# Half-width FFN blocks with three row tiles kept in SBUF, FFN passes among the attention rows, and the band built earlier

**Profiler page.** How to read it: one execution, slowest core, us unless ns; L and a number is a source line. 1 busy time by engine, 2 the same in 40 slices (tenths; PEclk the granted TensorE clock), 3 DMA queues, 4 the chain that set the end, 5 groups by cost and what they waited for, 6 DMA issues and landing times.

```text
span 1679.4 us, 19444 instructions; the slowest of 8 cores (1652.4 to 1679.4 us)
## 1 busy us (share of the span) xinstructions
PE 1292.3 (77%) x7008; PEld 666.2 (40%) x7008; DVE 870.8 (52%) x1114; ACT 182.4 (11%) x385; POOL 80.9 (5%) x128
## 2 busy tenths in 40 slices
PE   0215977949769598694974965666699999999999
PEld 0213433415434254242532533444444444444444
DVE  5776233435263343534344374554567777767840
ACT  1222000000000000000000003454600000000000
POOL 1111000000000000000000000000000000000000
PEclk9657998969879799797987987676799999999999
DMA  8468999999989999999999975435377767777741
GB/s 229 169 232 196 215 207 211 225 212 220 210 235 222 211 208 222 223 208 207 209 208 208 219 229 177 168 134 201 109 243 237 226 219 237 225 225 234 225 157 57
DMA packets 91086, 344.66 MB, mean 205 GB/s; under 512 B 9840, under 2 KB 22256, under 8 KB 67440
## 3 DMA queue, kind: packets, MB, share of 16 engines
q1 hardware_dynamic: 53696, 236.20, 46.0%
q0 software_dynamic: 14256, 70.42, 26.2%
q10 hardware_dynamic: 23040, 36.79, 5.9%
HBM read 360.24 MB, written 53.56 MB: 246 GB/s over the span
## 4 chain that ended last, share of the span: by engine, by line
DMA 49%; PE 30%; DVE 10%; issue 7%; ACT 2%; SPq 1%; DVEq 0%; ACTq 0%
PE ps L368 27%; DMA q<-qT 24%; DMA x1d<-xt 8%; DMA sz<-zeT 6%; DMA rows<-xp 4%; DMA rows<-x1d 3%; DVE W L562 3%; DMA x2d<-rows 2%; DVE qf L554 2%; DVE bn L524 2%; DVE h L537 1%; PE ps L359 1%; DVE rows L645 1%; DMA amd<-ams 1%; ACT junk L481 1%
## 5 line engine op out<-in xcount | busy, mean ns | idle before, releaser
L368 PE MATMUL ps<-W,hT 128*128 128x512 bf16 x4096 | 931.1, 385 | 152.9 <-DVE W L562 151.3
L368 PEld LDWEIGHTS ps<-W,hT 128*128 128x128 bf16 x4096 | 401.5, 99 | 659.3 <-issue 193.4
L554 DVE TENSOR_TENSOR qf<-q,sz 128x1024 f32<-128x1024 int32 x256 | 302.0, 1221 | 560.8 <-DMA q<-qT 489.1
L562 DVE TENSOR_TENSOR W<-qf,sz 128x1024 bf16<-128x1024 f32 x256 | 301.3, 1219 | 0.0
L348 PE MATMUL tp<-ident_bf,h 128*128 128x128 bf16 x768 | 85.7, 294 | 170.9 <-DVE h L537 106.5
L394 PE MATMUL pb<-w2s,w1s 128*128 128x276 bf16 (+2 forms) x1472 | 188.1, 288 | 27.3 <-DVE ams L597 14.6
L394 PEld LDWEIGHTS pb<-w2s,w1s 128*128 128x128 bf16 x1472 | 129.0, 99 | 87.0 <-issue 29.6
L348 PEld LDWEIGHTS tp<-ident_bf,h 128*128 128x128 bf16 x768 | 73.5, 144 | 183.2 <-issue 180.0
L464 ACT ACTIVATE junk<-xt 128x512 bf16<-128x512 f32 x64 | 40.3, 630 | 804.4 <-DVE xt L572 804.4
L653 DVE SCALAR_TENSOR_TENSOR xt<-ps,xt 128x512 f32<-128x512 f32 x64 | 44.1, 689 | 81.1 <-PE ps L368 80.7
L418 PE MATMUL ps<-am,hT 128*128 128x261 bf16 (+1 forms) x480 | 73.0, 304 | 0.0
(11 more groups left out here) (33 smaller groups left out, 206.7 us busy)
## 6 DMA issues: line engine op xcount, KB each, us to landing
q<-qT SPq DMA_DIRECT2D x128, 1024.0 KB, 9.4
w2s<-w POOLq DMA_DIRECT2D x32, 1104.0 KB, 18.5
w1s<-w POOLq DMA_DIRECT2D x64, 512.0 KB, 17.7
rows<-xp SPq DMA_DIRECT2D x8, 2048.0 KB, 8.7
xt<-xn SPq DMA_DIRECT2D x64, 256.0 KB, 12.9
x1d<-xt ACTq DMA_DIRECT2D x64, 256.0 KB, 12.6
rows<-x1d SPq DMA_DIRECT2D x8, 2048.0 KB, 8.5
x2d<-rows SPq DMA_DIRECT2D x8, 2048.0 KB, 6.7
```

The lines of the kernel that those rows point to most:

```text
L368: ins = t.matmul(ps[n % 4][:], hT_v[:, c, j * 128:(j + 1) * 128], W[:, slot * 512:(slot + 1) * 512], start=False, stop=(c == NC - 1))
L554: v.tensor_tensor(qf[:, o:o + 1024].rearrange("p (c t) -> p c t", t=512), q[:, o:o + 1024].rearrange("p (c t) -> p c t", t=512), sc.to_bro ...
L562: v.tensor_tensor(W[:, slot * 512:(slot + 2) * 512].rearrange("p (c t) -> p c t", t=512), qf[:, o:o + 1024].rearrange("p (c t) -> p c t", ...
```

**Starting point.**

| what | value |
|---|---|
| time, median of 3 runs | 1684.05 us (1676.68 to 1733.51) |
| the profiled execution: time, span of the core shown | 1681.0 us, 1679.4 us |
| PE, DVE, ACT busy | 1292.3, 870.8, 182.4 us |
| queue q0 (GpSimd's, `w1` and `w2`) | 70.42 MB, 26.2% of 16 engines' span |
| queue q1 (SyncE's, `q`, `x` and others) | 236.20 MB, 46.0% |
| chain that ended last | DMA 49%, PE 30%, DVE 10% |
| one dequantizing multiply, one add (DVE, 128x1024) | 1221 ns, 1219 ns |

**Computes.**

```python
def ffn(x):                                # weight 4096 x 4096, 4-bit values held as int32
    w = (qweight * scales + scaled_zeros).reshape(O, I)
    return einsum('bsi,oi->bso', x, w) + bias

def attn(x):
    a = einsum('ds,td->st', w1, w2) * sparse_mask   # the mask is a narrow band
    return gelu(einsum('bds,st->bdt', x, a) + b2, approximate=False)

x = x + 0.5 * ffn(layernorm(x))            # x: 8192 x 4096 float32
x = x + attn(layernorm(x))
x = x + 0.5 * ffn(layernorm(x))
```

**Patch.** Three of the eight row tiles of `x` (`KEPT`) stay in SBUF from the first layernorm to the first attention rows; the other five go through `x1d` in DRAM as before. The first FFN works in 16 blocks of 256 outputs, 128 passes of 33 matmuls of 256 columns, with pieces of 1 KB in each row of `x` and `x1d`. Three blocks of the band are computed among the first transposes and the other 29 after every third pass, to pass 87; `w1` has two half buffers and `w2` three. The band is loaded back when pass 124 is reached. The weights of the last two blocks of the first FFN stay in `W`, and one pass of the second FFN with them follows every attention row. The other 56 passes use `W` and a second buffer, `Y`, in turn; `Y` lies on the place of the band in SBUF. GELU now writes PSUM in place, and ScalarE copies the transposed rows of the attention.

```diff
+NBLK = 16
+F1_PASSES = NBLK * NJ
+F2_PASSES = 8 * NJ
+F1_UNITS = 4 * NBLK
+KEPT = 3
+LEFT = NJ - KEPT
+XT = 8
+B_EARLY = 3
+def b_after(S):
+    return (S - B_EARLY + 1) * 3
+B_AT = {b_after(S): S for S in range(B_EARLY, 32)}
...
+    lnrow, _ = at("lnrow", 2 * D, F32, 4, W_at)
+    h1, _ = at("h1", 2 * D, BF16, 2, q_at)
+    qf, _ = at("qf", 2 * 2048, F32, 4, q_at)
+    am, _ = at("am", 32 * WIN, BF16, 2, region)
+    h2, _ = at("h2", D, BF16, 2, region + 25216)
+    h3, _ = at("h3", D, BF16, 2, xt_at)
     hT2, _ = at("hT2", 2 * D, BF16, 2, q_at)
+    Y, _ = at("Y", 64 * 256, BF16, 2, region)
...
+    def x1_tile(n):
+        b, j = n // NJ, n % NJ
+        if j < KEPT:
+            return row(j, b * 256, b * 256 + 256)
+        m = left_index(n) % XT
+        return xt[:, m * 256:m * 256 + 256]
+    def pair_of(i):
+        p = i // NJ
+        return 7 if p == 0 else p - 1
...
+                    if n == 124:
+                        sp.wait_ge(b_pe, 64)
+                        sp.wait_ge(am_st[0], 16 * 16)
+                        sp.wait_ge(am_st[1], 16 * 16)
+                        for h in range(4):
+                            sp.dma_start(
+                                out=am[:, h * 8 * WIN:(h + 1) * 8 * WIN].rearrange(
+                                    "p (s t) -> p s t", t=WIN),
+                                in_=amd[h * 8:(h + 1) * 8].rearrange("s p t -> p s t"),
+                            ).then_inc(am_ld[h], 16)
+                for i in range(XT):
+                    sp.wait_ge(x1_st[i], 16 * LEFT * NBLK // XT)
+                sp.wait_ge(dq_ok, 2 * F1_UNITS)
...
                 for j in range(NJ):
+                    if j < LEFT:
+                        sp.wait_ge(a_ev, 8 * (j + 1))
+                        sp.dma_start(out=x2d[j, :, 0:3584], in_=row(j, 0, 3584)
+                                     ).then_inc(row_st[j % 3], 16)
                         sp.wait_ge(h_ok[2], j + 1)
                         sp.wait_ge(sq3, 8 * (j + 1))
+                        sp.wait_ge(row_st[j % 3], 16 * (j // 3 + 1))
+                        sp.wait_ge(yk_st[j % 3], 16 * (j // 3 + 1))
+                        sp.dma_start(out=row(j), in_=x1d[j + 3]).then_inc(row_ld[j % 3], 16)
+                load_q(F1_UNITS)
+                load_q(F1_UNITS + 1)
...
+                def load_w2(T, h):
+                    if T >= 3:
+                        g.wait_ge(b_pe, 2 * (T - 2) + h + 1)
+                    o = (T % 3) * NC * SLOT + h * 16 * SLOT
+                    g.dma_start(out=w2s[:, o:o + 16 * SLOT],
+                                in_=w2[T, h]).then_inc(w2_ld[2 * (T % 3) + h], 16)
+                def load_w1(S, h):
+                    if S >= 1:
+                        g.wait_ge(b_pe, 2 * (S - 1) + h + 1)
+                    g.dma_start(out=w1s[:, h * 2048:h * 2048 + 2048],
+                                in_=w1[2 * S + h]).then_inc(w1_ld[h], 16)
+                def load_b(S):
+                    for h in range(2):
+                        if 3 <= S + 1 < 32:
+                            load_w2(S + 1, h)
+                        load_w1(S, h)
...
+                def f1_pass(n):
+                    b, j = n // NJ, n % NJ
+                    if n >= 4:
                         t.wait_ge(f_ev, n - 3)
+                    out = ps[n % 4][:, 0:256]
+                    t.matmul(out, sel[:, (b // 2) * 128:(b // 2) * 128 + 128],
+                             bias[:, (b % 2) * 256:(b % 2) * 256 + 256], start=True, stop=False)
                     for c in range(NC):
+                        if b == 0 and c % 8 == 0:
+                            t.wait_ge(tr_ev[0], 4 * j + c // 8 + 1)
+                        if j == 0 and c % 4 == 0:
+                            t.wait_ge(dq_ok, 8 * b + c // 4 + 1)
+                        ins = t.matmul(out, hT_v[:, c, j * 128:(j + 1) * 128],
+                                       XY[0][:, b % 2, c, :], start=False, stop=(c == NC - 1))
+                    ins.then_inc(f_pe, 1)
+                def f2_pass(i):
+                    p, j, P = i // NJ, i % NJ, pair_of(i)
+                    if p == 0:
+                        t.wait_ge(f_ev, F1_PASSES + i)
+                        bank = ps[3]
+                    else:
+                        if i < NJ + 3:
+                            t.wait_ge(a_ev, 64)
+                        elif i == NJ + 3:
+                            t.wait_ge(f_ev, F1_PASSES + NJ)
+                        else:
+                            t.wait_ge(f_ev, F1_PASSES + i - 3)
+                        bank = ps[i % 4]
+                    t.matmul(bank[:], sel[:, P * 128:P * 128 + 128], bias[:], start=True, stop=False)
+                    for c in range(NC):
+                        if p == 0 and c % 8 == 0:
+                            t.wait_ge(tr_ev[2], 4 * j + c // 8 + 1)
+                        if p >= 1 and j == 0 and c % 4 == 0:
+                            U = F1_UNITS + 8 * (p - 1) + 2 * (c // 8) + 1
+                            t.wait_ge(dq_ok, 2 * U + (c % 8) // 4 + 1)
+                        ins = t.matmul(bank[:].rearrange("p (h t) -> p h t", t=256),
+                                       hT_v[:, c, j * 128:(j + 1) * 128],
+                                       XY[p % 2][:, :, c, :], start=False, stop=(c == NC - 1))
                     ins.then_inc(f_pe, 1)
                 def b_block(S):
                     if S >= 2:
+                        t.wait_ge(b_ev, 3 * (S - 1))
                     T0, T1 = max(S - 1, 0), min(S + 1, 31)
+                    m = T1 - T0 + 1
+                    out = pb[S % 2][:, 0:m * SLOT].rearrange("p (s t) -> p s t", t=SLOT)
+                    for h in range(2):
+                        for T in range(T0, T1 + 1):
+                            t.wait_ge(w2_ld[2 * (T % 3) + h], 16 * (T // 3 + 1))
+                        t.wait_ge(w1_ld[h], 16 * (S + 1))
+                        for e in range(16):
+                            c = 16 * h + e
                             ins = t.matmul(
+                                out, w1s[:, h * 2048 + e * 128:h * 2048 + e * 128 + 128],
+                                w2_v[:, 0:m, c, :], start=(c == 0), stop=(c == NC - 1))
+                        ins.then_inc(b_pe, 1)
...
+                        bank = apb[m % 5]
+                        if m >= 5:
+                            t.wait_ge(a_ev, m - 4)
+                        elif m < 3:
+                            t.wait_ge(f_ev, F1_PASSES - 3 + m)
                         else:
...
+                    transposes(0, j, h1[:, (j % 2) * D:(j % 2) * D + D], True)
+                    if j in (1, 3, 5):
+                        b_block(j // 2)
                 for n in range(F1_PASSES):
+                    f1_pass(n)
+                    if n in B_AT:
+                        b_block(B_AT[n])
                 transposes(1, 0, h2, False)
                 a_row(0)
                 for s in range(1, NJ):
                     transposes(1, s, h2, False)
                     a_row(s)
                     transposes(2, s - 1, h3, True)
+                    f2_pass(s - 1)
                 transposes(2, NJ - 1, h3, True)
+                f2_pass(NJ - 1)
+                for i in range(NJ, F2_PASSES):
+                    f2_pass(i)
...
+                    evac_hT2(r)
+                    if r >= 2:
+                        store_y(r - 2)
                     for k in range(8):
                         m = 8 * r + k
                         s.wait_ge(a_pe, m + 1)
+                        s.activation(apb[m % 5][:], apb[m % 5][:], AF.Gelu).then_inc(a_gl, 1)
                         if k >= 1:
                             square3(m - 1)
                     square3(8 * r + 7)
                     if r >= 1:
                         evac_hT(2, r - 1)
...
+                        b, u = U // 4, U % 4
+                        v.wait_ge(sz_ld[b % 2], 32 * (b // 2 + 1))
+                        if U == 0:
+                            v.wait_ge(h_ok[0], NJ)
+                        if b >= 2:
+                            v.wait_ge(f_pe, NJ * (b - 1))
+                        scale = sz[:, (b % 2) * 512:(b % 2) * 512 + 256]
+                        zero = sz[:, (b % 2) * 512 + 256:(b % 2) * 512 + 512]
+                        dst = XY[0][:, b % 2]
+                    else:
+                        V = U - F1_UNITS
+                        k, u, h = V // 8, V % 8 // 2, V % 2
+                        v.wait_ge(sz2_ld[k % 2], 32 * (k // 2 + 1))
+                        if k == 0:
+                            v.wait_ge(a_pe, 64)
+                        else:
+                            v.wait_ge(f_pe, F1_PASSES + NJ * k)
+                        o = h * 256
+                        scale = sz2[k % 2][:, o:o + 256]
+                        zero = sz2[k % 2][:, o + 512:o + 768]
+                        dst = XY[(k + 1) % 2][:, h]
...
+                    if j in (3, 5, 7):
+                        evict_b((j - 3) // 2)
```

(223 more changed lines are left out.)

392 lines of the change are left out of this document (141 added, 251 removed).

**Outcome.** Faster: a run takes 3.0% less time than it did.

The changed kernel takes 0.970 of the time of the kernel before (95% interval 0.963 to 0.977), 1625.6 to 1631.8 us beside 1676.7 and 1684.1 us. The median of all its runs in that comparison, 1651.0 us, is left aside, because in some of them the cores of one die were slower at a lower granted clock. A second comparison gave 0.969 (0.965 to 0.972). The prediction was 1625 us.

A forecast was written before the change was run, and what follows sets the result against it. The prediction took the DMA engines as the limit of the first FFN with the band (0.98 of their time taken). Its terms, 1684 - 35 - 20 + 13 - 17, gave 1625 us, range 1575 to 1675.

The forecast's parts named there:

- the first FFN: First FFN stage, layernorm included: fewer DMA bytes and early band blocks, less the losses, end it about 35 us earlier net.
- The band's store and reload: Between first FFN and attention: storing and reloading the band, 23 us on the chain, mostly goes, saving 20 us.
- The row store and reload: In the attention: the store and reload that set a row's 27.4 us goes, as three rows stay in SBUF.
- The FFN passes between the rows: In the attention: a 7 us pass and an extra order of norms make a row about 29 us, 13 lost in all.
- The wait behind the attention: Second FFN: 8 passes fewer save 55 us, a dequantization waiting for the attention exposes some 38, leaving 17 saved.
- fewer bytes: First FFN with the band: q prefetches, x loads and x1 stores leave, some 75 us, less about 25 for 1 KB pieces.
- behind the band: Last 38 passes of the first FFN: paced by PE at about 3.5 us each, some 35 us of DMA time unused.
- Three band blocks computed in the layernorm: Layernorm: three band blocks fill DMA time left idle there, worth about 30 us.
- The thin buffers: First FFN with the band: the band's thinner weight buffers should cost 10 us.
- The way to a slower kernel: Band blocks, one block of weights buffered: each waits for its load, 4 us more in 29 blocks, about 1740 us; slower: 0.08.

**Why the prediction was right, and which of its terms were not.**

The forecast was 1625 us, 59 us less; the profiled executions differ by 49 us (1679.4 and 1630.2), and the ratio is 0.970. The direction and the sum held. Two terms were mis-sized, in opposite directions: the first FFN was to save 25 us more than it did, and the attention was charged 20 us too much. That the sum came within 10 us is in part luck.

**The main cause: transfers left the chain around the attention, and FFN passes moved into its waits.** Some 39 of the 49 us lie behind the first FFN.

- *The band's store and reload.* Predicted 20 us. The way from the end of the first FFN to the attention shrank from 22 to 4 us, 18 less: right. This was read from the two traces and not tried by itself.
- *The row store and reload.* In the kernel before, with two row buffers, a row of the attention waited for its buffer to be stored and loaded again. With a third row buffer alone, and nothing else of the change, the attention fell from 193.8 to 164.3 us from its first to its last matmul (means over the cores) and the kernel to 0.986 of its time. This is the largest single gain that a run shows.
- *The FFN passes between the rows.* A pass takes 7.1 us in the second FFN. Six of the eight lie between the attention's first and last matmul; with the passes' matmuls left out that stretch took 173.8 us instead of 185.2, so they cost 1.9 us each there. The prediction had the attention 13 us longer; it became 7 shorter. Its first error was to take 27.4 us, the distance of two rows on the chain, for every row, where eight rows took 192 us, 24 each. Its second was to charge each pass its full 7 us.
- *The wait behind the attention.* Predicted: 55 us saved by eight passes fewer, 38 of a dequantization exposed, 17 left. Measured: 15 left, but both parts were smaller and their errors cancel. Two of the eight passes still lie behind the attention's last matmul, and the other six are worth 43 us (6 x 7.1). `Y`, which lies on the band's place, cannot be filled until the attention has read the band; with that dequantization left out the stretch to the end fell from 458.2 to 429.6 us, so 28.6 us of the gain is given back there.

**The term that was too large: the first FFN, 35 us predicted, 10 measured** (5 by its last matmul, as a mean over the cores). Up to its end, DMA time taken, by the DMA share of each stage, fell by 44 us (906 to 862), near the 50 that the prediction had for fewer bytes. Idle DMA time rose by 34 us, from 86 (42 in the layernorm, 44 in the FFN) to 120 (37 in the layernorm, 20 in the FFN with the band and 63 in its passes without the band), where the prediction had 15 more in all: 30 less from blocks of the band in the layernorm, 35 more behind the band, 10 more from thinner buffers.

- *Three band blocks computed in the layernorm were to be worth 30 us, as they fill idle DMA time.* This is the step that failed: as written the layernorm's idle DMA time fell by only 5 us, and the blocks were worth less than nothing. The constants stood behind 3 MB of band weights in one queue, so the first transposes waited until 66 us; with the constants ahead of the weights the kernel took 0.960 of the time of the kernel before, and the first FFN ended 14 us sooner. With the constants first and no early blocks it ended 7 us later than with the constants first and the blocks. So early blocks are worth 7 us and late constants cost 14. The Trainium skill, "DMA: Bandwidth & Descriptors", section "Queues, rings and completion order", says that on each engine a ring's descriptors are consumed in order; the landing of the last of the constants agrees, 59.8 us behind the weights and 21.6 ahead of them.
- *Why only 7.* DMA time filled early is not won if the end of the band moves forward as well: the passes after it are paced by TensorE (3.6 us each, as predicted; there are 40, where the prediction counted 38), and in 137 us of them 63 us of DMA time went unused, not 35.
- *The thin buffers* were to cost 10 us. They cost nothing that shows: the DMA share of the stage was 0.97 beside 0.95, and its idle time fell from 44 to 20 us. They were not tried by themselves. The way to a slower kernel, 4 us more for each of 29 blocks, did not occur.

**What to carry to other kernels.**

A stage whose rows wait for a store and a reload has room: take the transfer off the chain with one more buffer first, then put independent matmuls into what remains; here they cost 1.9 us of their own 7.1. When work is moved ahead into idle time of the engine that limits, look at the stage that it leaves: it must be able to use what was freed. Small constants that the first instruction needs belong ahead of bulk loads in their queue.

**What was not expected of the hardware.**

More matmuls made the others faster: in the same stretch of the attention the granted clock was 0.88 with the passes and 0.73 without, and the transposes took 248 and 289 ns. The last three row loads of 2 MB in the layernorm, one behind the other, took 8.4, 8.4 and 8.2 us in the kernel before, and 14.4, 12.6 and 11.3 us in the changed kernel beside the band's weights from another queue, although the DMA share over the stage, 0.80, was not full. In the changed kernel with the constants first and no band weights in the layernorm they took 10.7, 7.3 and 8.7 us.
